# Expert stage of a top-2 mixture of experts: 128-row pieces with their own expert, two to a step, in place of 256-row blocks

### What does this kernel compute?

```python
def _L0_ffn_ref(x, ln_gamma, ln_beta, gate_w, w1, w2):     # E, K, C, F = 8, 2, 256, 512
    xf = x.reshape(-1, Cc)
    rn = (xf - mu) * jax.lax.rsqrt(var + EPS) * ln_gamma + ln_beta
    probs = jax.nn.softmax(rn @ gate_w.T, axis=-1)
    rw, sel = jax.lax.top_k(probs, K)
    comb = jnp.sum(jax.nn.one_hot(sel, E, dtype=xf.dtype) * rw[..., None], axis=1)
    h = jax.nn.gelu(jnp.einsum('nc,efc->enf', xf, w1), approximate=False)
    y = jnp.einsum('enf,ecf->enc', h, w2)
    out = jnp.einsum('enc,ne->nc', y, comb)
...
    h = _layernorm(x, axis=-1) * (1 + ca) + sa
    x = x + ga * _L0_attn_ref(h, ...)                      # gated recurrence with causal convolutions
    h = _layernorm(x, axis=-1) * (1 + cb) + sb
    x = x + gb * _L0_ffn_ref(h, ...)
```

### What was edited?

The table has one entry per piece of 128 rows (136 pieces), each with its own first row and expert, and a step of the expert stage takes two pieces: 68 steps in place of 71. The regions of the experts are padded to 128 rows in place of 256, and 8 spare pieces take the place of 7 spare blocks. A step loads its rows in two DMAs, reads two expert numbers per product, and its first product runs in matmuls of 128 columns, each piece with its own weights. The second product was in matmuls for 128 rows before; it now takes its weights by piece as well. The tag of the second choice is told by a comparison with two table entries.

```diff
 SUB = BLK // P
 ROW = C + 2
-REGION = N + BLK
-BLOCKS = 2 * N // BLK + E - 1
-SPARE = E - 1
+REGION = N + P
+BLOCKS = (2 * N // P + E - 1 + SUB - 1) // SUB
+PIECES = BLOCKS * SUB
+SPARE = PIECES - 2 * N // P
 ZW = TAPS - 1 + T
 STAGE = (M * E * F + FC * E * C) // B
...
         mod_rows = nc.dram_tensor("mod_rows", [B, 4 * C], F32, kind="Internal").ap()
-        sorted_x = nc.dram_tensor("sorted_x", [E * REGION + SPARE * BLK, ROW], F32, kind="Internal").ap()
-
-        expert_y = nc.dram_tensor("expert_y", [2 * N + (E + SPARE) * BLK, C], F32, kind="Internal").ap()
+        sorted_x = nc.dram_tensor("sorted_x", [E * REGION + SPARE * P, ROW], F32, kind="Internal").ap()
+
+        expert_y = nc.dram_tensor("expert_y", [2 * N + (E + SPARE) * P, C], F32, kind="Internal").ap()
...
         ones16 = sb("ones16", [P, P], F16)
         expert_id = sb("expert_id", [P, E])
-        number = sb("number", [P, BLOCKS])
+        number = sb("number", [P, PIECES])
         minus_half = sb("minus_half", [P, J])
         conv = sb("conv", [P, M, TAPS])
...
                 nc.gpsimd.iota(base[:], pattern=[[REGION, E]], base=0, channel_multiplier=0,
                                allow_small_or_imprecise_dtypes=True).then_inc(consts, 1)
-                nc.gpsimd.iota(number[:], pattern=[[1, BLOCKS]], base=0, channel_multiplier=0,
+                nc.gpsimd.iota(number[:], pattern=[[1, PIECES]], base=0, channel_multiplier=0,
                                allow_small_or_imprecise_dtypes=True).then_inc(consts, 1)
                 nc.gpsimd.iota(tokens[:], pattern=[[P, J]], base=0, channel_multiplier=1,
...
         slots_f = place(at, [2 * J])
         slots_b = place(at, [2 * J], I32)
+        tables_at = at[0]
         assert at[0] <= KEPT_AT
         tp, prj = bank[0:2], bank[2:4]
...
         at = [0]
-        padding = place(at, [(E + SPARE) * SUB, ROW])
+        padding = place(at, [E + SPARE, ROW])
+        assert at[0] <= 7740
+        at = [7740]
         after_padding = at[0]
         assert at[0] <= mixer_end
         spread = place(at, [TILES, E])
         ratio = place(at, [TILES])
         denom = place(at, [TILES])
-        skipped, row, which_f = (place(at, [BLOCKS]) for _ in range(3))
-        reached, jumps = place(at, [BLOCKS, E]), place(at, [BLOCKS, E])
+        beside = [tables_at]
+        skipped, row, which_f = (place(beside, [PIECES]) for _ in range(3))
+        assert beside[0] <= KEPT_AT
+        reached, jumps = place(at, [PIECES, E]), place(at, [PIECES, E])
         cnt, nblk, cum, jump, no = (place(at, [E]) for _ in range(5))
         cnt_i = place(at, [E], I32)
         free_i = place(at, [E], I32)[0:1]
-        from_row, which = (place(at, [BLOCKS], I32)[0:1] for _ in range(2))
+        from_row, which = (place(at, [PIECES], I32)[0:1] for _ in range(2))
         assert at[0] <= dead_end
         table_dve, table_ok, padding_ok, padded = map(sem, ("table_dve", "table_ok", "padding_ok", "padded"))
...
                 sp.wait_ge(padding_ok, 2)
-                sp.dma_start(sorted_x[E * REGION:E * REGION + SPARE * BLK, :].rearrange("(s p) c -> p s c", p=P),
-                             padding[:, E * SUB:(E + SPARE) * SUB]).then_inc(padded, 16)
+                sp.dma_start(sorted_x[E * REGION:E * REGION + SPARE * P, :].rearrange("(s p) c -> p s c", p=P),
+                             padding[:, E:E + SPARE]).then_inc(padded, 16)
                 sp.wait_ge(free_ok, 1)
                 for e in range(E):
-                    first = sp.value_load(free_i[0:1, e:e + 1], min_val=0, max_val=E * REGION - BLK)
-                    sp.dma_start(sorted_x[bass.ds(first, BLK), :].rearrange("(s p) c -> p s c", p=P),
-                                 padding[:, e * SUB:(e + 1) * SUB]).then_inc(padded, 16)
+                    first = sp.value_load(free_i[0:1, e:e + 1], min_val=0, max_val=E * REGION - P)
+                    sp.dma_start(sorted_x[bass.ds(first, P), :], padding[:, e]).then_inc(padded, 16)
                 sp.wait_ge(padded, 16 * (E + 1))
...
                     x1_ok.wait(dve, B - 1)
-                    tiles = (E + SPARE) * SUB // 2
+                    tiles = (E + SPARE) // 2
                     nc.vector.memset(padding[:, half * tiles:(half + 1) * tiles], 0.0).then_inc(zeroed, 1)
...
                         tagged.wait(dve, B - 1)
                         nc.vector.memset(padding[:, :, C + 1], -1.0).then_inc(padding_ok, 1)
-                        nc.vector.tensor_scalar(padding[:, :, C], number[:, 0:(E + SPARE) * SUB], float(P), tokens[:, 0:1],
+                        nc.vector.tensor_scalar(padding[:, :, C], number[:, 0:E + SPARE], float(P), tokens[:, 0:1],
                                                 ALU.mult, ALU.add).then_inc(padding_ok, 1)
...
                 table_link(nc.vector.scalar_tensor_tensor(cnt, expert_id[:], -float(REGION), base[:], ALU.mult, ALU.add))
-                table_link(nc.vector.tensor_scalar(cnt_i, cnt, float(BLK - 1), None, ALU.add))
-                table_link(nc.vector.tensor_scalar(cnt_i, cnt_i, BLK.bit_length() - 1, None, ALU.arith_shift_right))
+                table_link(nc.vector.tensor_scalar(cnt_i, cnt, float(P - 1), None, ALU.add))
+                table_link(nc.vector.tensor_scalar(cnt_i, cnt_i, P.bit_length() - 1, None, ALU.arith_shift_right))
                 table_link(nc.vector.tensor_copy(nblk, cnt_i))
                 table_link(nc.vector.memset(no, 0.0))
                 table_link(nc.vector.tensor_tensor_scan(cum, nblk, no, 0.0, ALU.add, ALU.add))
-                table_link(nc.vector.tensor_scalar(jump, nblk, -float(BLK), float(REGION), ALU.mult, ALU.add))
-
-
-                table_link(nc.vector.tensor_tensor(reached, number[:].unsqueeze(2).to_broadcast([P, BLOCKS, E]),
-                                                   cum.unsqueeze(1).to_broadcast([P, BLOCKS, E]), ALU.is_ge))
-                table_link(nc.vector.tensor_tensor(jumps, reached, jump.unsqueeze(1).to_broadcast([P, BLOCKS, E]),
+                table_link(nc.vector.tensor_scalar(jump, nblk, -float(P), float(REGION), ALU.mult, ALU.add))
+
+
+                table_link(nc.vector.tensor_tensor(reached, number[:].unsqueeze(2).to_broadcast([P, PIECES, E]),
+                                                   cum.unsqueeze(1).to_broadcast([P, PIECES, E]), ALU.is_ge))
+                table_link(nc.vector.tensor_tensor(jumps, reached, jump.unsqueeze(1).to_broadcast([P, PIECES, E]),
                                                    ALU.mult))
                 table_link(nc.vector.tensor_reduce(skipped, jumps, AX.X, ALU.add))
-                table_link(nc.vector.scalar_tensor_tensor(row, number[:], float(BLK), skipped, ALU.mult, ALU.add))
+                table_link(nc.vector.scalar_tensor_tensor(row, number[:], float(P), skipped, ALU.mult, ALU.add))
                 table_link(nc.vector.tensor_reduce(which_f, reached, AX.X, ALU.add))
                 table_link(nc.vector.tensor_scalar(which_f, which_f, float(E - 1), None, ALU.min))
...
         expert_dve = sem("expert_dve")
         spread_ok, exp_ok = sem("spread_ok"), sem("exp_ok")
-        rows_in = [count(f"rows_in{s}", 16) for s in range(2)]
+        rows_in = [count(f"rows_in{s}", 16 * SUB) for s in range(2)]
         y_out = [count(f"y_out{s}", 16 * SUB) for s in range(2)]
         tag_ok, second_ok, index_ok = count("tag_ok", 1, 2), count("second_ok", 1), count("index_ok", 1)
...
                     sp.wait_ge(rows_t.sem, rows_t.at(i - 2))
                     sp.wait_ge(tag_ok.sem, tag_ok.at(i - 2))
-                    first = sp.value_load(from_row[0:1, bass.ds(i, 1)], min_val=0,
-                                          max_val=E * REGION + (SPARE - 1) * BLK)
-                    sp.dma_start(xin[s], sorted_x[bass.ds(first, BLK), :].rearrange("(s p) c -> p s c", p=P)
-                                 ).then_inc(rows_in[s].sem, 16)
+                    for t in range(SUB):
+                        first = sp.value_load(from_row[0:1, bass.ds(SUB * i + t, 1)], min_val=0,
+                                              max_val=E * REGION + (SPARE - 1) * P)
+                        sp.dma_start(xin[s][:, t], sorted_x[bass.ds(first, P), :]).then_inc(rows_in[s].sem, 16)
                 block_steps(sp, step)
...
                         dve.wait_ge(tag_ok.sem, tag_ok.at(i))
-                        nc.vector.tensor_scalar(second[s], tag[s][:, 1], which_f[:, bass.ds(i, 1)], float(N),
-                                                ALU.not_equal, ALU.mult).then_inc(second_ok.sem, 1)
+                        nc.vector.tensor_tensor(second[s], tag[s][:, 1], which_f[:, bass.ds(SUB * i, SUB)],
+                                                ALU.not_equal).then_inc(second_ok.sem, 1)
                         for n in range(2):
...
                         if reuses(i):
                             dve.wait_ge(y_out[s].sem, y_out[s].at(half - 1))
```

(27 more changed lines are left out.)

### Where does the old version spend its time?

The page is one execution under the profiler, slowest core; times in us unless marked ns, Lnnn a source line. Parts: engine busy times, 40 slices in busy tenths (PEclk is TensorE's granted clock), DMA queues, the critical chain, the costliest instruction groups (busy, mean ns, idle before and its releaser), DMA issues. The chain is left out here.

```text
span 1117.3 us, 23737 instructions
## 1 busy us (share of the span) xinstructions
PE 866.8 (78%) x6272; PEld 652.3 (58%) x6273; DVE 804.8 (72%) x2046; ACT 466.6 (42%) x826; POOL 504.5 (45%) x460
## 2 busy tenths in 40 slices
PE   4789898788898888798421999999999999994000
PEld 2356455555455555455310888889888888993000
DVE  4578999989999899998652555555555555552997
ACT  2456555455445455444211343344443343341432
POOL 1024765556665556675752233333333333332454
PEclk9788988888998888998755999999999999998555
DMA  4211122222212222211226333333333333323996
GB/s 133 83 53 53 39 81 86 76 80 89 66 61 76 75 85 85 71 38 57 85 83 164 87 94 94 94 91 87 92 93 94 90 94 94 94 85 99 348 347 220
DMA packets 82349, 112.18 MB, mean 100 GB/s; under 512 B 9280, under 2 KB 69184, under 8 KB 82320
## 3 DMA queue, kind: packets, MB, share of 16 engines
q1 hardware_dynamic: 69360, 76.31, 24.0%
q0 software_dynamic: 12960, 35.54, 8.8%
HBM read 63.88 MB, written 47.94 MB: 100 GB/s over the span
## 5 line engine op out<-in xcount | busy, mean ns | idle before, releaser
L1038 POOL DMA_INDIRECT expert_y<-arena x142 | 140.1, 987 | 282.0 <-ACT arena L1083 241.6
L539 POOL DMA_INDIRECT sorted_x<-arena x128 | 130.3, 1018 | 63.2 <-issue 35.4
L1165 PE MATMUL bank<-arena,WEH 128*128 128x256 f16 x568 | 155.4, 274 | 0.0
L1164 PE MATMUL bank<-arena,WEH 128*128 128x256 f16 x568 | 155.4, 274 | 0.0
L1166 PE MATMUL bank<-arena,WEL 128*128 128x256 f16 x568 | 155.3, 273 | 0.0
L1180 PE MATMUL bank<-WEH,arena 128*128 x568 | 155.0, 273 | 0.0
L1182 PE MATMUL bank<-WEH,arena 128*128 x568 | 154.8, 273 | 0.0
L1181 PE MATMUL bank<-WEL,arena 128*128 x568 | 154.8, 273 | 0.0
L1077 ACT ACTIVATE arena<-bank 128x512 f32<-128x512 f32 x142 | 84.8, 597 | 93.1 <-PE bank L1166 93.1
L1120 DVE TENSOR_SCALAR arena<-arena 128x512 f16<-128x512 f32 x142 | 60.6, 427 | 73.6 <-ACT arena L1077 69.6
L1083 ACT ACTIVATE arena<-bank 128x512 f32<-128x512 f32 x71 | 42.4, 597 | 150.1 <-PE bank L1182 150.1
(11 more groups left out here) (179 smaller groups left out, 2110.3 us busy)
## 6 DMA issues: line engine op xcount, KB each, us to landing
arena<-sorted_x SPq DMA_DIRECT2D x71, 258.0 KB, 3.0
arena<-expert_y SPq DMA_DIRECT2D x32, 512.0 KB, 5.7
X<-in_x SPq DMA_DIRECT2D x16, 512.0 KB, 5.0
arena<-in_w SPq DMA_DIRECT2D x16, 512.0 KB, 3.4
out_x<-X SPq DMA_DIRECT2D x16, 512.0 KB, 4.2
arena<-mod_rows SPq DMA_DIRECT2D x32, 128.0 KB, 4.9
arena<-mod_rows SPq DMA_DIRECT2D x16, 256.0 KB, 4.5
expert_y<-arena POOLq DMA_INDIRECT x142, 2.4
```

What stands on the lines that cost most here:

```text
L539: pool.indirect_dma_start(sorted_x, bass.IndirectOffsetOnAxis(ap=slots_b[:, i:i + 1], axis=0), buffer[:, i % J], None).then_inc(scattered. ...
L1038: pool.indirect_dma_start(expert_y, bass.IndirectOffsetOnAxis(ap=index[s][:, t:t + 1], axis=0), yo[s][:, t], None).then_inc(y_out[s].sem, 16)
L1164: nc.tensor.matmul(dst, WEH[:, cols], xh[s][:, m], start=m == 0, stop=False)
L1165: nc.tensor.matmul(dst, WEH[:, cols], xl[s][:, m], start=False, stop=False)
```

### How fast was the old version?

| | us |
|---|---|
| time, median of three runs (range) | 1116.48 (1114.8 to 1117.1) |
| time of the profiled execution, its span | 1117.3 |
| TensorE busy with matmuls | 866.8 (78%) |
| VectorE busy | 804.8 (72%) |
| ScalarE busy | 466.6 (42%) |
| GpSimd busy | 504.5 (45%) |
| first transpose to last transpose of the expert stage | 611.2 to 1004.7 |

### What did the forecast say?

TensorE's sequencer was to set the pace: 68 steps x 8.6 us = 585 us against 71 x 5.67 = 403, +182 us, less 3 us of padding wait, gives 1295; lowered slightly for overlap to 1285 us, range 1225 to 1320.

### Did it help?

The edit cost 22.4% of the run time.

The kernel after took 1366.74 us (median of four runs, 1366.47 to 1367.33) against 1116.32 us before (median of four), a ratio of 1.2237 (95% interval 1.222 to 1.2255). The direction was forecast, but the time lies 47 us above the top of the range (1225 to 1320).

A forecast was written before the change was run, and what follows sets the result against it.

The forecast's parts named there:

- columns are not what matters: Expert stage on TensorE: 48 matmuls of 128 columns stream as many as 24 of 256; three steps fewer gain 17 us.
- the sequencer becomes the limit: Expert stage: the sequencer's work, 4.8 us of a 5.67 us step and hidden before, rises to 8.6 us, above TensorE's 5.7.
- the sequencer's sum: Sequencer time of an expert step after the change: 4.2 us, 2.2 us and twice 1.1 us, together 8.6 us.
- the term for the reads: Expert-number reads on the sequencer: two ahead of each product, about 1.1 us, twice a step; one read holds it 0.6 us.
- The products: Sequencer time after: first product, 48 matmuls and 16 groups, 4.2 us; second product, 8 groups, 2.2 us.
- the forecast's sum of 1295: Whole kernel: +182 us in the expert stage and 3 us off for padding writes give 1295 us.
- the start of the stage: Ahead of the expert stage: half of the padding writes go, taking 3 us of the wait on them.
- The rival of the prediction: Expert stage: register operations run ahead, TensorE keeps 5.67 us a step, 17 and 3 us gained: 1096 us; faster 0.06.
- Both prices: Sequencer, estimated from the kernel before: 28 ns for a matmul with its load, 0.18 us for a group of register operations.

### Why the direction was right and the time too low

**The main cause.** The change gives each of the two pieces of a step its own expert, and so its own weight addresses. TensorE's own sequencer has to work these out in registers ahead of the matmuls: 16 groups of register operations a step for the first product and 8 for the second, in place of 8 and 4, and four reads of an expert number in place of two. It has no pause in a step of the kernel after and takes 9.7 us for it in the loop (9.55 over the whole stage), where the matmuls alone need 5.8. With both pieces on one expert, and everything else of the change kept, the kernel took 1105.6 us against 1366.7: the whole loss is there. With the four reads kept and the addresses shared it took 1173.0 us. So the 12 further groups of register operations cost 193.7 us (2.85 us a step, 0.237 each), and the two further reads 67.4 us (0.99 us a step: they take some 1.4 us, and about 0.4 us of that still fits beside the matmuls).

**Right: columns are not what matters.** The prediction said that 48 matmuls of 128 columns stream as many columns as 24 of 256 and would cost TensorE no more. With one expert for both pieces they started 0.055 us apart at clock 1.00, half of the 0.109 us of the wide ones. By the columns alone the kernel would have become faster, as it does with one expert: 9.9 us less than before. Its step was 5.75 us (385.5 us for 67 steps) against 5.62, so the price of the split was small but not nothing; three steps fewer and an earlier start of the stage bring more than these 0.13 us a step.

**Right: the sequencer becomes the limit.** The forecast compared the sequencer's time a step (4.8 us, estimated) with the matmuls' (5.67 us) and saw that doubling its work would turn them round. The margin was smaller than forecast: in the kernel before, each read made twice, with no other change, already turned them round (1182.7 us against 1115.5), so the sequencer had only about 0.4 us a step to spare.

**The step that failed: the sequencer's sum was 1.0 us a step too small, in the term for the reads.** The sum was 8.6 us: 4.2 for the first product, 2.2 for the second with the transposes, and 1.1 for each pair of reads. A step in the loop of the kernel after takes 9.7 us on the sequencer: 4.0 for the first product, 2.2 for the second with the start of the next step, and 1.8 for each pair of reads with what goes with it (rounded parts). The products were sized well. The reads were not: the forecast took 0.6 us for a read and 1.1 for two, and what a loop adds to a read was left out. In the trace the loads of the pairs start 0.65 to 0.8 us apart, and the register operations for the address of the table entry and for the numbers that the waits ask for come on top. The mean of 9.55 us is 0.95 us over the sum, and 68 times that is 65 of the 72 us between the forecast's sum of 1295 and 1366.7. The rest is small: the step before took 5.62 us and not 5.67 (3.5 us in 71 steps), the last stretch grew by 2.3 us beyond the one longer step in it, and the profiled execution of the kernel before was some 3 us longer than its median; the earlier start took 2.4 us more off than forecast.

**Why it went unseen.** The prices were read from the second and third step, which are written out ahead of the loop. There a read needs no computed table address and the waits ask for constants. Most steps are in the loop, where both take register operations (32 to 74 ns each by their rows), and where every second step ends in a branch (208 ns by its row). In the kernel after, the three full steps ahead of the loop took 9.1 us each (transposes at 614.1 and 641.4 us), those in the loop 9.7. So of the 1.1 us that a step of the loop takes above the sum, 0.6 belong to the loop and 0.5 were missing without it. The trace of the kernel before had rows of the loop, but there the sequencer also pauses when it is ahead, so the time between its rows was no price: at 803.0 us it was 1.0 us ahead of the matmuls, and its next row comes 0.5 us later, with 12 matmuls between like those that took it 0.1 us at 621.9 us; a read at 804.2 us lasts 627 ns, the same read of the next step 303.

**A small miss: the start of the stage.** The forecast took 3 us off for less padding, as a part of VectorE's wait in the routing. That wait is for the scatter of the tokens before (`scattered` in the code), not for padding, and it stayed at 5.7 us. The stage yet started 5.4 us earlier (605.8 us in place of 611.2). Perhaps not all of that is the change: in the kernel before with each read made twice, whose padding is unchanged, it started at 608.6, against 605.4 to 605.9 in the three runs with smaller padding. The eight padding writes of the experts end earlier (kernel before, then after; the last start, and the time to landing):

```profile
L515 SPq DMA_DIRECT2D sorted_x<-arena x8: 372/372/420, 590.0 to 598.8; - x8
...
DMA to landing us min/median/max: 3.0/5.1/6.6
```

```profile
L521 SPq DMA_DIRECT2D sorted_x<-arena x8: 332/332/373, 587.9 to 595.7; - x8
...
DMA to landing us min/median/max: 2.3/2.6/3.0
```

SyncE waits for these landings before the stage begins, so they are the likely reason; no run changed them alone. VectorE's table, with 136 entries in place of 71, did not delay the start: its last instruction begins at 594.3 us, ahead of the last padding write.

**The rival of the prediction** (register operations run far enough ahead, TensorE keeps its pace, 1096 us) fell: in the kernel after the first matmul of a product starts 0.1 us after its group of register operations, with nothing queued ahead of it.

### What carries over to other kernels?

Where matmuls take their operands at addresses computed from a register, count the groups of register operations and the reads of a number into a register in a step, beside the matmuls: here a group cost the sequencer 0.237 us (they start 0.24 us apart with three matmuls to a group in the kernel after and with six in the run with shared addresses), and a read 0.65 to 0.8 us. Splitting a tile so that each half has its own index doubled these here (24 groups and four reads a step in place of 12 and two), while the columns stayed the same. Price them in a step of the loop (9.7 us here), not in one written out ahead of it (9.1), and where the sequencer does not pause.

### What did the runs show of the hardware?

Here a matmul with its weight load cost TensorE's sequencer almost nothing beside the register operations. In the kernel before, in a step where the queue was short, the last 12 matmuls of the second product need no new address, and they passed between the product's last register operation and the next wait:

```profile
L1181 PEldq ALU_OP  x4: 32/32/32, 621.0 to 621.9; - x4
```

```profile
L1148 PEldq EVENT_SEMAPHORE  x1: 51/51/51, 622.0 to 622.0; - x1
```

That is some 0.1 us for 12, against 0.237 us for one group (two instructions of 46 and 32 ns by their rows; the rest of the time stands between the rows). The prediction had put a matmul at 28 ns and a group at 0.18 us. Both prices were off, and the sums of the products came out well by luck of the mix: 8 of the 12 new groups come with three new matmuls each, which makes 0.26 us by the prediction and 0.24 in the trace, and the 4 others come with none. In the kernel before the sequencer had only about 0.4 us in 5.67 to spare (an estimate from the doubled reads), and nothing in the page's busy shares shows that: they give PE 78% and PEld 58%, and have no entry for the sequencer.
